# A graph attention block: attention vectors folded on VectorE, layer-2 score terms taken from the features, set-up work on GpSimd

## The diff under test

- `u` is made on VectorE. One row of `a_heads` is spread over the partitions by four products (`a_rows`) into four PSUM banks, and 16 multiply-and-sum instructions (`u_heads`) go over `W_heads` as it was loaded. The transposed copy (1 MB) is neither made nor loaded.
- Layer 2's score terms are summed on VectorE from the features in PSUM (`f2_cols`, 16 multiply-and-sums and 8 small copies), ahead of `v_hi`. `u_out` (16 multiply-and-sums), `out_cols`, `out_rows` and the two small ScalarE copies per graph go; `project_out` writes 256 columns and not 260.
- Mask and bias rows are made on GpSimd, and one low part of `W_heads` too.
- The residual in `ffn_out` is added by two float32 transposes of `elu_o`, in place of four products with the identity.
- Warm-up products: 14 and not 24. All four engines have new orders, and `BANK` is new.

```diff
-WARM_UP, WARM_UP_BANK = 24, 7
+WARM_UP, WARM_UP_BANK = 14, 7
...
             load_x_t(0)
-            load_w_heads_t(0)
-            load_w_heads_t(1)
             for k in range(4):
                 load_w_heads(k)
...
-            sp.wait_ge(u_ready, 2)
+            sp.wait_ge(a_ready, H)
             sp.dma_start(raw_wo, w_out).then_inc(wo_loaded, 16)
-            sp.wait_ge(wh_lo_dve, 2)
-            sp.wait_ge(wh_lo_pool, 2)
+            sp.wait_ge(wh_lo_dve, 1)
+            sp.wait_ge(wh_lo_pool, 3)
+            sp.wait_ge(u_done, 4)
+            sp.dma_start(a_out_b[:, :], a_out.partition_broadcast(P)).then_inc(ao_loaded, 16)
...
+            def a_rows(q):
+
+                ps = take("a", q)
+                pe.wait_ge(a_loaded, 16)
+                nc.tensor.matmul(ps[:, :], ones_r[0:1, 0:P].bitcast(F32), a_heads_row[:, 2 * q * O:2 * (q + 1) * O],
+                                 start=True, stop=True).then_inc(a_ready, 1)
...
                 if g == 0 and mc == 0:
-                    pe.wait_ge(wh_lo_pool if half else wh_lo_dve, FC)
+                    pe.wait_ge(wh_lo_dve, 1)
+                    pe.wait_ge(wh_lo_pool, 3 if half else 1)
...
-                        mm = nc.tensor.matmul(ps[:, 0:VN], ht[s][:, slot, oc, mc * P:(mc + 1) * P], wo[t][:, k, :],
+                        mm = nc.tensor.matmul(ps[:, 0:O], ht[s][:, slot, oc, mc * P:(mc + 1) * P], wo[t][:, k, :],
...
-            out_rows(), u_heads(0), u_heads(1), project(0, 0), f_rows(0), project(0, 1), project(0, 2), project(0, 3)
+            a_rows(0), a_rows(1), a_rows(2), a_rows(3), project(0, 0), project(0, 1), project(0, 2), project(0, 3)
+            f_rows(0), project(1, 0), project(1, 1), f_rows(1), scores(0, 0), scores(0, 1), scores(0, 2), scores(0, 3)
...
             def v_hi(g, mc):
-                act.wait_ge(po_done[mc], H * (g + 1))
+                act.wait_ge(f2_sums_done, NC * g + mc + 1)
                 ps = bank[BANK["v", g, mc]]
                 copy(v[0][:, g % V_SLOTS, mc, :], ps[:, 0:O]).then_inc(v_hi_done, 1)
-                copy(f2pad[:, g % 2, mc, 0:FCOLS], ps[:, O:VN]).then_inc(f2_cols_done, 1)
...
+            def u_heads(k):
+
+                half, c = k // FC, k % FC
+                dve.wait_ge(wh_loaded[k], 16)
+                dve.wait_ge(a_ready, HALF * (half + 1))
+                if k >= 2:
+                    dve.wait_ge(u_done, k - 1)
+                for h in range(HALF * half, HALF * (half + 1)):
+                    for j in range(2):
+                        ins = nc.vector.tensor_tensor_reduce(
+                            u_terms[:, 4 * (k % 2) + 2 * (h % HALF) + j, :], bank[BANK["a", h]][:, j * O:(j + 1) * O],
+                            raw_wh[:, c, h * O:(h + 1) * O], 1.0, 0.0, ALU.mult, ALU.add, u_sum[:, c, h, j:j + 1])
+                ins.then_inc(u_done, 1)
...
+            def f2_cols(g, mc):
...
+                cols = f2pad[:, g % 2, mc, 0:FCOLS].rearrange("p (j e) -> p j e", e=2)
+                for j in range(2):
+                    ins = nc.vector.tensor_tensor_reduce(f2_terms[:, j, :], bank[BANK["v", g, mc]][:, 0:O],
+                                                         a_out_b[:, j * O:(j + 1) * O], 1.0, 0.0, ALU.mult, ALU.add,
+                                                         cols[:, j, 0:1])
+                ins.then_inc(f2_sums_done, 1)
+                dve.wait_ge(f2_sums_done, n + 1)
+                nc.vector.tensor_copy(cols[:, :, 1], cols[:, :, 0]).then_inc(f2_cols_done, 1)
...
-            setup_dve(), xt_lo(0), wheads_lo(0), wheads_lo(1), masks(), u_split(), bias_rows(), project_lo(0, 0)
-            f_split(0), factors(0), project_lo(0, 1), u_out(0), project_lo(0, 2), u_out(1), logits(0, 0)
+            setup_dve(), xt_lo(0), wheads_lo(0), u_heads(0), u_heads(1), u_heads(2), project_lo(0, 0), u_heads(3)
+            u_split(), project_lo(0, 1), project_lo(0, 2), project_lo(0, 3), f_split(0), factors(0), project_lo(1, 0)
```

More of the change, by code:

```diff
@@ L73, in gat_block @@
         row_h = sb("row_h", [P, 3, H], F32)
-        a_out_row = sb("a_out_row", [1, 2 * O], F32)
+        f2pad = sb("f2pad", [P, 2, NC, P], F32)
         wh = pair("wh", [P, FC, H * O])
-        wo = pair("wo", [P, KC, VN])
+        wo = pair("wo", [P, KC, O])
         w12s = pair("w12", [P, 2, OC, O])
         u_in = pair("u_in", [P, FC, P])
-        a_heads_c = sb("a_heads_c", [P, OC, H, 2], F32)
-        uo_sum = sb("uo_sum", [P, KC, 2], F32)
+        u_sum = sb("u_sum", [P, FC, H, 2], F32)
+        a_out_b = sb("a_out_b", [P, 2 * O], F32)
         b12r = sb("b12r", [P, 2 * O], F32R)
@@ L135, in gat_block @@
         rs2 = sb("rs2", [P, G, NC], F32)
+        a_heads_row = raw_b[0:1, :]
+        u_terms = att[:, :, :, :].rearrange("p s c n -> p (s c) n")
         raw_adj = elu_w[:, 0, :].bitcast(I32)
@@ L146, in gat_block @@
         wh_loaded = [sem(f"wh{k}_loaded") for k in range(4)]
-        wh_t_loaded = [sem(f"wh_t{half}_loaded") for half in range(2)]
         a_loaded, adj_loaded, wo_loaded, ao_loaded, w12_loaded, b12_loaded, gb_loaded = (
@@ L152, in gat_block @@
         wh_hi_done, wh_lo_dve, wh_lo_pool = sem("wh_hi_done"), sem("wh_lo_dve"), sem("wh_lo_pool")
-        u_ready, u_hi_done, u_made = sem("u_ready"), sem("u_hi_done"), sem("u_made")
-        uo_done, uo_hi_done, out_made = sem("uo_done"), sem("uo_hi_done"), sem("out_made")
+        a_ready, u_done, u_hi_done, u_made = sem("a_ready"), sem("u_done"), sem("u_hi_done"), sem("u_made")
         last_h_lo, last_probs2, last_o_lo = sem("last_h_lo"), sem("last_probs2"), sem("last_o_lo")
-        ones_made, warm, ao_ready = sem("ones_made"), sem("warm"), sem("ao_ready")
+        ones_made, warm = sem("ones_made"), sem("warm")
         wo_hi_done, wo_lo_done = sem("wo_hi_done"), sem("wo_lo_done")
@@ L168, in gat_block @@
         po_done = [sem(f"po{mc}_done") for mc in range(NC)]
-        v_hi_done, f2_cols_done, v_lo_done = (sem(f"{s}") for s in ("v_hi_done", "f2_cols_done", "v_lo_done"))
+        v_hi_done, f2_sums_done, f2_cols_done, v_lo_done = (
+            sem(f"{s}") for s in ("v_hi_done", "f2_sums_done", "f2_cols_done", "v_lo_done"))
         f2_ready, f2_hi_done, f2_sp_done, lr2_done = (
@@ L215, in read_out @@
                 return v_lo_done, NC * at[0] + at[1] + 1
-            if kind == "u":
-                return u_made, 1
+            if kind == "a":
+                return u_done, FC * (at[0] // HALF + 1)
             if kind == "r":
                 return scaled, NC * at[0] + at[1] + 1
-            if kind == "ao":
-                return uo_done, KC
             return {"f": f_sp_done, "f2": f2_sp_done, "z2": logits2_done, "t2": pt2_lo_done, "o": o_elu_done,
@@ L285, in _ @@
                                              pattern=[[-HROWS, H], [-stride, 2]], channel_multiplier=1), 4 + kind)
+            nc.gpsimd.memset(f2pad[:, :, :, :], 0.0)
             nc.gpsimd.memset(eps_c[:, :], EPS)
@@ L312, in w12_lo, with masks, bias_rows @@
                 nc.gpsimd.tensor_tensor(part[1], raw_w12, part[0], ALU.subtract).then_inc(w12_lo_done, 1)
+            def masks():
+                pool.wait_ge(adj_loaded, 16)
+                nc.gpsimd.tensor_scalar(flat(mask[:, :, :]), raw_adj, 0.0, MASKED, ALU.is_le,
+                                        ALU.mult).then_inc(masks_made, 1)
+            def bias_rows():
+                pool.wait_ge(b12_loaded, 16)
+                pool.wait_ge(rows_made, 1)
+                link(nc.gpsimd.tensor_copy(b12_hi, raw_b12), 7)
+                link(nc.gpsimd.tensor_scalar(b12_hi, b12_hi, row_w[0:2, 2:3], None, ALU.mult), 8)
+                nc.gpsimd.tensor_tensor(b12r[0:2, :], raw_b12, b12_hi, ALU.add).then_inc(bias_made, 1)
             def norm(g, h):
@@ L366, in rstd2 @@
                                         ALU.pow).then_inc(rs2_done, 1)
[L368 to L375, removed]
+            wheads_lo(1), wheads_lo(2), wheads_lo(3), bias_rows(), xt_lo(1), masks(), wout_lo(0), xt_lo(2), norm(0, 0)
+            norm(0, 1), norm(0, 2), wout_lo(1), xt_lo(3), norm(0, 3), norm(1, 0), norm(1, 1), w12_lo(), norm(1, 2)
+            h_lo(0, 0), residual(0), h_lo(0, 1), h_lo(0, 2), norm(1, 3), h_lo(0, 3), norm(2, 0), h_lo(1, 0)
+            h_lo(1, 1), norm(2, 1), norm(2, 2), norm(2, 3), h_lo(1, 2), h_lo(1, 3), norm(3, 0), residual(1)
+            norm(3, 1), h_lo(2, 0), h_lo(2, 1), residual(2), norm(3, 2), h_lo(2, 2), norm2(0), norm(3, 3), h_lo(2, 3)
+            residual(3), h_lo(3, 0), norm2(1), h_lo(3, 1), o_lo(0), h_lo(3, 2), norm2(2), rstd1(0, 0), rstd1(0, 1)
+            o_lo(1), rstd2(0, 0), o_lo(2), rstd1(1, 0), rstd1(1, 1), rstd2(0, 1), rstd2(1, 0), rstd2(1, 1)
+            rstd1(2, 0), rstd1(2, 1), rstd2(2, 0), rstd2(2, 1), rstd1(3, 0), rstd1(3, 1), rstd2(3, 0), rstd2(3, 1)
         @block.tensor
@@ L430, in f_rows @@
                               FC).then_inc(f_ready, 1)
[L432 to L437, removed]
             def scores(g, h):
@@ L538, in ffn_out @@
```

(163 more changed lines are left out.)

73 lines of the change are left out of this document (10 added, 63 removed), and 31 rows, old and new, of the table BANK.

## The program it belongs to

```python
def gat_heads(x, adj, W, a):                 # x [B,256,256], W [H,256,256], a [H,512]
    Wh = einsum('bnf,hfo->bhno', x, W)
    f1 = einsum('bhno,ho->bhn', Wh, a[:, :O])
    f2 = einsum('bhno,ho->bhn', Wh, a[:, O:])
    e = leaky_relu(f1[:, :, :, None] + f2[:, :, None, :], 0.01)
    e = where(adj > 0, e, -1e9)
    return einsum('bhnm,bhmo->bhno', softmax(e), Wh)

h = elu(gat_heads(x, adj, W_heads, a_heads))               # 4 heads
out = elu(gat_heads(concat_heads(h), adj, W_out, a_out))   # layer 2, one head
ffn = relu(out @ w1 + b1) @ w2 + b2
y = layernorm(x + layernorm(ffn + out) * gamma + beta)
```

## The kernel as it stood

| | |
|---|---|
| median of 3 runs | 142.14 us (141.27 to 142.15) |
| the profiled execution | 141.03 us |
| its span on the slowest core | 139.2 us (8 cores: 137.6 to 139.2) |
| PE busy | 124.8 us (90%) |
| VectorE (DVE) busy | 107.7 us (77%) |
| ScalarE (ACT) busy | 96.5 us (69%) |
| GpSimd (POOL) busy | 75.4 us (54%) |
| DMA | 7.52 MB |

### One profiled run, no edit

The page is one execution under the profiler, slowest core; times in us unless marked ns, Lnnn a source line. Parts: engine busy times, 40 slices in busy tenths (PEclk is TensorE's granted clock), DMA queues, the critical chain, the costliest instruction groups (busy, mean ns, idle before and its releaser), DMA issues. The chain is left out here.

```text
span 139.2 us, 2705 instructions; the slowest of 8 cores (137.6 to 139.2 us)
## 1 busy us (share of the span) xinstructions
PE 124.8 (90%) x882; PEld 117.0 (84%) x882; DVE 107.7 (77%) x325; ACT 96.5 (69%) x236; POOL 75.4 (54%) x93
## 2 busy tenths in 40 slices
PE   6989999999999979999999998999899997995700
PEld 6689888889999959999999997999899987984700
DVE  6304889999999997999554979462999668999791
ACT  4106338999999998999999999699745566351000
POOL 4005606177886096393699595059934703436361
PEclk9965589999999999999999999999999999999985
DMA  3999596011020000000000000000000110011112
GB/s 95 220 283 325 155 347 242 2 32 46 0 75 5 0 0 0 5 2 0 2 5 2 0 0 0 5 0 0 0 5 0 38 38 2 5 38 38 38 38 75
DMA packets 3907, 7.52 MB, mean 54 GB/s; under 512 B 563, under 2 KB 1587, under 8 KB 3766
## 3 DMA queue, kind: packets, MB, share of 16 engines
q1 hardware_dynamic: 3748, 7.35, 16.3%
q10 hardware_dynamic: 146, 0.01, 0.1%
HBM read 6.31 MB, written 1.05 MB: 53 GB/s over the span
## 5 line engine op out<-in xcount | busy, mean ns | idle before, releaser
L319 POOL TENSOR_TENSOR att<-att,inv 128x512 f32<-128x512 f32 x16 | 17.0, 1067 | 16.1 <-DVE inv L903 16.1
L333 POOL TENSOR_TENSOR ht_lo<-elu_w,ht_hi 128x512 fp32r<-128x512 f32 x15 | 19.4, 1301 | 8.1 <-ACT ht_hi L581 8.1
L481 PE MATMUL bank<-wo_hi,ht_hi 128*128 128x260 f32 x64 | 19.0, 297 | 1.0 <-DVE f_sp L869 1.0
L393 PE MATMUL bank<-pt_hi,proj_hi 128*128 128x256 f32 x64 | 18.6, 291 | 0.7 <-issue 0.7
L481 PE MATMUL bank<-wo_lo,ht_hi 128*128 128x260 f32 x64 | 18.1, 283 | 0.0
L481 PE MATMUL bank<-wo_hi,ht_lo 128*128 128x260 f32 x64 | 18.0, 282 | 0.0
L393 PE MATMUL bank<-pt_lo,proj_hi 128*128 128x256 f32 x64 | 18.0, 282 | 0.0
L393 PE MATMUL bank<-pt_hi,proj_lo 128*128 128x256 f32 x64 | 18.0, 281 | 0.0
L636 ACT ACTIVATE att<-att,negmax 128x256 f32<-128x256 f32 x32 | 16.0, 506 | 0.0
L917 DVE SCALAR_TENSOR_TENSOR elu_w<-bank,elu_w 128x512 f32<-128x512 f32 x16 | 10.8, 680 | 4.5 <-ACT elu_w L662 4.4
L393 PE MATMUL bank<-wh_hi,xt_hi 128*128 128x512 f32 x32 | 13.5, 422 | 0.0
(11 more groups left out here) (142 smaller groups left out, 402.2 us busy)
## 6 DMA issues: line engine op xcount, KB each, us to landing
x_buf<-in_x_t SPq DMA_DIRECT2D x4, 256.0 KB, 8.9
raw_b<-in_w_heads_t SPq DMA_DIRECT2D x2, 512.0 KB, 6.9
raw_a<-in_w_heads SPq DMA_DIRECT2D x4, 256.0 KB, 8.1
raw_b<-in_w_out SPq DMA_DIRECT2D x1, 1024.0 KB, 6.6
x_buf<-in_x_rows SPq DMA_DIRECT2D x4, 256.0 KB, 4.6
out_y<-raw_a SPq DMA_DIRECT2D x8, 128.0 KB, 1.9
raw_a<-in_w SPq DMA_DIRECT2D x1, 512.0 KB, 7.0
elu_w<-in_adj SPq DMA_DIRECT2D x1, 256.0 KB, 8.4
```

The costliest lines, as they stand in the source:

```text
L319: nc.gpsimd.tensor_tensor(att[:, s, :, :], att[:, s, :, :], inv[:, s, :].unsqueeze(2).broadcast_to([P, NC, N]), ALU.mult).then_inc(probs_d ...
L333: nc.gpsimd.tensor_tensor(flat(ht[1][:, s, :, :]), elu_w[:, (i - 1) % ELU_SLOTS, :], flat(ht[0][:, s, :, :]), ALU.subtract).then_inc(h_lo_ ...
L393: mm = nc.tensor.matmul(ps, lhs(a, i), rhs(b, i), start=(start and i == 0 and j == 0), stop=(last_stop and i == n - 1 and j == 2))
L481: mm = nc.tensor.matmul(ps[:, 0:VN], ht[s][:, slot, oc, mc * P:(mc + 1) * P], wo[t][:, k, :], start=(k == 0 and j == 0), stop=(k == KC - 1 ...
```

## Forecast, written ahead of the run

TensorE was taken to set the pace once fed, with waiting for bytes before that. A front gain of 8 us, less 2 us not passed on, gave net 6 us: 136.0 us, range 133.0 to 139.5.

## Measured

The edit cost 1.0% of the run time.

The changed kernel takes 143.31 us (median of 5 runs, 143.05 to 143.47), beside 142.14 us for the kernel before. The ratio is 1.0101, with a 95% interval of 1.0067 to 1.0136; it is formed from the means, without one slow run of the kernel before (152.12 us). The prediction was 136.0 us with a range of 133.0 to 139.5; the time lies 3.8 us above the range, on the other side of no change.

The account below looks back on a forecast made before the run.

Parts of the forecast that it names:

- W_heads there near 6 us, TensorE fed from about 8 us and not 13.8: Kernel start: 1 MB less ahead of W_heads saves 3.3 us or more; first projection starts near 8 us, gaining 5.8 us.
- The upper clock holds through the first projections, worth 2 us: First projections: full-width work follows warm-up without the two-column stretch, so the upper clock level holds, giving about 2 us more.
- u costs 16 sums of 0.42 us on VectorE, so scores gain 4 to 5 us: Before first scores: u takes 7 us with its split; score terms gain only 4 to 5 us while graph 1's projections fill TensorE.
- Layer 2's sums are as many as u_out's, with 0.8 us more at the last graph: Layer 2: as many sums as before, now in each graph's chain, costing about 0.8 us at the last graph.
- 2 us off for what does not pass on: Mid-kernel: ScalarE is full and passes on only part of a head start; 2 us deducted, leaving net 6 us.
- The way to the other side: Strongest counter-case: VectorE sums and GpSimd steps starve TensorE, clock drops, new orders lose 8 us: 144 us; slower by over 1%: 0.05.
- the 8 us that were put down for it: Front of the kernel: 5.8 us from the earlier first projection plus about 2 us from the upper clock.

## Looking back

### Why the prediction was wrong

The prediction said 136.0 us, and the kernel took 143.31, 1.0% more than before. **The main cause is that the new orders put four short VectorE instructions (the right-hand factors R of graph 0's scores, a tensor_scalar in SBUF) beside two subtractions on GpSimd.** They took 4.51 us and not 1.38. TensorE waited 2.57 us for them on every core and then, on the core that ended last, ran for 3.4 us at the lower clock. With one wait added on GpSimd, so that the two do not overlap, and no work taken away, the kernel took 138.91 us, about 4.4 us less, and was 2.1% faster than the kernel before. With TensorE kept busy by idle products during the wait, the clock stayed up and R stayed slow, and the kernel took 141.61 us: so 1.2 to 1.7 of the 4.4 us were the clock. The second cause is of the same kind: eight copies of two elements in the new layer-2 sums took up to 1.05 us each beside GpSimd. Written as reductions they took 0.15 us each, and that alone gave 140.76 us. With both places mended and the 24 warm-up products back the kernel took 135.76 us.

How the two engines get in each other's way is seen from the runs. The first R ended as GpSimd's subtraction ended; with GpSimd idle all four took 1.38 us; and a reduction ran through in 0.15 us where a copy waited 1.02. The Trainium skill, SBUF — State Buffer, "Who interferes with whom", has the rule: copy, cast and tensor_scalar on VectorE can use a port pair that it shares with GpSimd, whoever comes first holds it for the whole instruction, and a reduction never needs it. The traces agree, with 2.39 us for the first R beside 2.39 us of subtraction; the subtraction had started at 22.26 us, and the instruction ahead of R ended at 22.29. In one point the measurements differ from "whoever comes first": on one core of the changed kernel four casts took their usual 0.39 us inside a GpSimd tensor_scalar of 1.93 us that had started 0.95 us earlier, and on three cores of the kernel with the added wait they took 0.39 to 0.40 us beside the same instruction.

Point by point:

- *W_heads there near 6 us, TensorE fed from about 8 us and not 13.8.* Half right: the first projection started at 9.3 to 11.7 us, 2.7 us earlier in the mean and not 5.8. Three terms were mis-sized. ScalarE waited for the second part of W_heads until 7.1 to 7.9 us on the five cores that started first (10.17 us less the 3.3 us of the load that is gone is 6.9, not 6), and there the low part from GpSimd came last, at 9.3 to 10.1 us. On the other three cores the four spreading products, which were to fit with the warm-up into 8 us, took 7.19 us and ended at 11.7 us; elsewhere they took 3.8 to 4.0 us.
- *The upper clock holds through the first projections, worth 2 us.* Wrong. Their starts stood 0.43 us apart (512 columns at 1.2 GHz) in the changed kernel, and with 24 warm-up products too. Ahead of them stood the spreading products, which read one partition; whether these were the reason no run showed.
- *u costs 16 sums of 0.42 us on VectorE, so scores gain 4 to 5 us.* Wrong, and this is the step that failed most. The sums took what was said, 0.42 us each, but the step was priced from VectorE's own work alone. The last four sums stood behind the first projection's low part, for which VectorE idled 1.8 to 2.6 us, and the casts behind them took up to 2.7 us and not 0.39. So u was ready at 17.9 to 18.7 us, against 13.7 to 15.8 before: later, not earlier. Then R took 4.51 us and not 1.38. The first scores came 4.7 us later on the slowest core. With R's wait removed they still came 2.4 us later in the mean (22.6 to 24.2 us against 20.5 to 22.2), with products of graph 1 ahead of them, and that kernel was the faster one.
- *Layer 2's sums are as many as u_out's, with 0.8 us more at the last graph.* The sums cost as forecast. The tail after the last layer-2 transposes took 26.4 us against 26.9 before. The cost lay in the copies, in the middle of the kernel, which the sum left out: 2.0 to 2.6 us.
- *2 us off for what does not pass on.* Far too little, as the two collisions cost about 7 us.
- *The way to the other side: VectorE's sums and GpSimd's extra steps hold back scores, TensorE starves and drops to the lower level, 144 us.* This came nearest, within 0.7 us, but slower by over 1% was given 0.05. It named the wait and the clock; it did not name that two engines which are each half free can block one another, and it laid the loss on the sums and on added work, which cost what was said. Its 8 us of loss is near the 7 us of the two collisions. Nothing in the sum compared what VectorE and GpSimd do at the same time.

With both places mended and the longer warm-up, 135.76 us is within 0.3 us of the 136.0 forecast. That is partly chance, as the front gave less than the 8 us that were put down for it.

### What to carry to other kernels

When a change moves work to GpSimd or reorders VectorE, lay the two timelines side by side and look for copies, casts and tensor_scalars in SBUF beside GpSimd's tensor_tensor work, ahead of a step that TensorE waits for; a small one is no safer, since a copy of two elements waited a microsecond. A wait that keeps the two apart, or another kind of instruction with the same result, is a one-line cure; here the first gave 4.4 us and the second 2.0 to 2.6. A stall of TensorE costs more than its length: here 2.6 us of waiting brought another 1.2 to 1.7 us of lower clock.

### What the runs showed of the hardware

- A VectorE copy of 2 elements per partition took 0.17 us alone and up to 1.05 us beside a GpSimd tensor_tensor; a reduction of the same elements took 0.15 us in the middle of one.
- Which GpSimd instruction runs matters: beside two of its tensor_tensors in a row (2x512 and 128x512, 1.28 us each) four VectorE casts in SBUF took up to 2.7 us, and inside its tensor_scalar of 1.93 us (int32 to bf16) they took 0.39. Four casts that read PSUM took 0.37 to 0.39 us beside a tensor_tensor as well.
- Products of 512 columns that read one partition stood 0.43 us apart or 0.85 by the starts of their weight loads (eight records in 3.9 or 7.2 us), a factor of two as between the two levels of the clock, though the granted clock reads 1.00 in both. The upper level did not last behind them: with 24 warm-up products and W_out's low part after R the granted clock was 0.99 to 1.00 from 8 to 10 us on four cores and 0.50 to 0.83 on the others, and from 10 to 12 us it was 0.50 to 0.65 on all eight.
- The granted clock of the windows can read 1.00 where the array is at the lower level. From 12 to 17 us core 3 of the changed kernel shows 1.00, and its starts are 0.43 us apart. The distance of starts is the safer reading. The Trainium skill, TensorE: Matmul & The Clock Gate, "Wait — 56ns, not 53.3ns?", puts 512 columns at 426.7 ns at the lower clock; the trace agrees.
